# GpSimd loads an expert's first-tile number and waits for landed scatters ahead of its wait for the tile's output

**Profiler page.** The page is one execution under the profiler, slowest core; times in us unless marked ns, Lnnn a source line. Parts: engine busy times, 40 slices in busy tenths (PEclk is TensorE's granted clock), DMA queues, the critical chain, the costliest instruction groups (busy, mean ns, idle before and its releaser), DMA issues. The chain is left out here.

```text
span 1530.0 us, 30402 instructions
## 1 busy us (share of the span) xinstructions
PE 1339.4 (88%) x9298; PEld 902.8 (59%) x9298; DVE 995.6 (65%) x2781; ACT 755.4 (49%) x1577; POOL 612.5 (40%) x758
## 2 busy tenths in 40 slices
PE   3689999999999999999999679997729999999997
PEld 3345556655555556556554354554418887877875
DVE  6797887778777877787778467676634443443432
ACT  2356665665556555666566352121105555555543
POOL 1123322333233323332232221677754555555555
PEclk9799999999999999999999899999869999999999
DMA  9211221122112111221111021465434666665655
GB/s 276 66 59 57 69 66 63 64 67 67 64 60 69 63 62 65 67 67 63 62 65 44 31 74 37 159 221 179 155 132 75 104 96 96 101 99 93 98 87 74
DMA packets 134866, 134.60 MB, mean 88 GB/s; under 512 B 24128, under 2 KB 128320, under 8 KB 134720
## 3 DMA queue, kind: packets, MB, share of 16 engines
q1 hardware_dynamic: 108608, 96.96, 20.3%
q0 software_dynamic: 26112, 35.81, 13.9%
HBM read 34.49 MB, written 47.33 MB: 53 GB/s over the span
## 5 line engine op out<-in xcount | busy, mean ns | idle before, releaser
L418 ACT ACTIVATE PR<-logit 128x512 f32<-128x512 f32 x640 | 368.0, 607 | 321.7 <-PE logit L566 321.2
L671 DVE CUSTOM_DVE_ANT_0 score<-score,causal 128x384 f32<-128x384 f32 (+1 forms) x512 | 314.0, 638 | 127.9 <-PE score L542 125.9
L351 POOL TENSOR_SCALAR_AFFINE_SELECT PR<-PR 128x640 f32<-128x640 f32 (+2 forms) x384 | 173.0, 482 | 440.5 <-ACT PR L418 440.5
L542 PE MATMUL score<-KS,QS 96*128 96x128 bf16 (+3 forms) x1024 | 273.8, 307 | 12.9 <-DMA KS<-part 7.4
L566 PE MATMUL logit<-QS,KS 98*128 98x256 bf16 (+3 forms) x1024 | 241.8, 302 | 48.8 <-DMA QS<-nm 20.4
L1588 POOL DMA_INDIRECT out<-e_y,e_rows x136 | 211.7, 1557 | 177.0 <-issue 93.6
L1488 PE MATMUL e_pu<-ew_hi,e_xT 128*128 x544 | 194.5, 398 | 0.0
L1573 DVE TENSOR_TENSOR e_h<-e_gate,e_pu 128x256 f32<-128x256 f32 x136 | 57.3, 421 | 204.6 <-ACT e_gate L1558 197.2
L566 PEld LDWEIGHTS logit<-QS,KS 98*128 98x128 bf16 x1024 | 86.5, 98 | 142.4 <-ACT PR L418 81.6
L579 PE MATMUL opsum<-PR,V_sb 128*17 128x512 f32 (+3 forms) x2048 | 154.0, 442 | 2.0 <-issue 2.0
L542 PEld LDWEIGHTS score<-KS,QS 96*128 96x128 bf16 x1024 | 100.4, 98 | 84.5 <-issue 37.2
(11 more groups left out here) (161 smaller groups left out, 2313.7 us busy)
## 6 DMA issues: line engine op xcount, KB each, us to landing
QS<-part SPq DMA_DIRECT2D x384, 64.0 KB, 2.6
KS<-part SPq DMA_DIRECT2D x384, 64.0 KB, 2.6
e_rows<-sorted_rows SPq DMA_DIRECT2D x136, 129.0 KB, 2.5
out<-sums SPq DMA_DIRECT2D x16, 512.0 KB, 3.2
x_sb<-x SPq DMA_DIRECT2D x3, 2048.0 KB, 18.6
x_sb<-ew SPq DMA_DIRECT2D x12, 512.0 KB, 5.2
out<-e_y,e_rows POOLq DMA_INDIRECT x136, 3.9
x_sb<-x SPq DMA_DIRECT2D x4, 512.0 KB, 5.4
```

What stands on the lines that cost most here:

```text
L351: pool.affine_select(out=v, in_=v, compare_op=ALU.is_ge, fill=0.0, base=0, pattern=([[0, v.shape[1]]] if k < 2 else []) + [[1, P]], channe ...
L418: act.activation(PR[:, g % 2, k // 5, k % 5, :], logit[:, n % 2, :], ACT.Exp).then_inc(logit_free, 1)
L542: mm = pe.matmul(out, QS[0:ROWS1, h, qt * P:(qt + 1) * P], KS[0:ROWS1, h, 0:cols], start=True, stop=by_add)
L671: dve.tensor_tensor_reduce(out=score[:, n % 3, 0:cols], in0=score[:, n % 3, 0:cols], in1=causal[:, S - cols:S], scale=1.0, scalar=2 * MASK ...
```

**Old kernel.**

| | us |
|---|---|
| device time, median of 3 (lowest to highest) | 1535.38 (1535.04 to 1536.76) |
| the profiled execution, its span | 1531.74, 1530.0 |
| TensorE busy (all stages) | 1339.4 (88%) |
| GpSimd busy (all stages) | 612.5 (40%) |
| scatters of the expert stage: 136 starts, first to last | 1153.65 to 1523.17 |
| one scatter on GpSimd, median | 1.557 |
| a scatter from issue to landing, median | 3.9 |
| a load of a tile's rows from issue to landing, median | 2.5 |
| spacing of scatters that are late and follow each other (1235.75, 1237.61, 1239.47, 1241.33) | 1.86 |

**Computes.**

```python
x = x + attention(layernorm(x))                      # 16 heads of 16, causal
xf = layernorm(x).reshape(-1, 256)                   # 8192 tokens
scores = sigmoid(xf @ gate_w.T)
sel = top_k(scores + expert_bias, 2)                 # two experts for each token
# the 16384 (token, expert) rows, sorted by expert, each times its score
for e in range(8):
    h = silu(routed @ w1[e].T) * (routed @ w3[e].T)
    out_r += where(row is e's, h @ w2[e].T, 0)
out = shared.at[tok_idx].add(out_r * score)          # shared: a ninth expert for all
x = x + out
```

**Change tried.** For every tile but the first, the load of the expert's first-tile number and the wait on `done` come ahead of the wait on `y_ready`, which ScalarE raises when the tile's output is in `e_y`. Of the two increments of `passed` for each tile one remains, behind the wait on `done`; nothing waits for `passed`.

```diff
         for s in steps(pool):
             if t := tile(s, DOWN):
                 k = t.ring
+                if t.c:
+                    begins = pool.value_load(T.begins[0:1, t.c:t.c + 1], min_val=0, max_val=ST_TILES - 1)
+                    pool.wait_ge(done, begins + CREDIT)
+                    settle(pool, T.passed)
                 pool.wait_ge(y_ready, t.times(1, 1))
-                if t.c:
-
-                    settle(pool, T.passed)
-                    begins = pool.value_load(T.begins[0:1, bass.ds(t.times(1), 1)] if t.i is not None else T.begins[0:1, t.c:t.c + 1],
-                                             min_val=0, max_val=ST_TILES - 1)
-                    pool.wait_ge(done, begins + CREDIT)
-                settle(pool, T.passed)
                 pool.indirect_dma_start(out=out_dram[:, :],
                                         out_offset=bass.IndirectOffsetOnAxis(ap=rows[:, k, D:D + 1].bitcast(U32), axis=0),
                                         in_=y[:, k, :], in_offset=None, compute_op=ALU.add).then_inc(sent[k], 16)
```

**Forecast.** It took TensorE's 2.54 us per tile, delayed by the loop through the ring, as the expert stage's bound. Ordinary tiles 9 us, boundaries 4 and tail 0.9, together 14 us off 1535.38, gave 1521.5 us, between 1514 and 1529.

**Outcome.** Faster: a run takes 1.4% less time than it did.

| | before | after |
|---|---|---|
| device time, median (lowest to highest), us | 1535.81 (1535.04 to 1536.76) | 1513.1 (1509.24 to 1517.06) |
| ratio, 95% interval | | 0.9857 (0.9837 to 0.9876) |
| the profiled execution, its span, us | 1531.74, 1530.0 | 1512.41, 1510.7 |
| first and last eviction of the expert stage, us | 1152.30, 1520.00 | 1153.13, 1502.30 |
| from the first to the last eviction, us | 367.70 | 349.17 |

The two profiled spans differ by 19.3 us. Of that 18.53 us lie between the first and the last eviction, and 1.54 us behind the last one, whose scatter starts 1.16 instead of 2.70 us after it. The first eviction comes 0.83 us later than before, which takes that much back. So in these two executions the time came from the expert stage and from nowhere else.

What follows compares the result with a forecast made beforehand.

Steps and rivals of the forecast that it cites:

- The loop: Expert stage: four tiles of TensorE, 10.2 us, must cover scatter, landing, row load, product, eviction and next issue; late by 0.4 us.
- the 0.74 us called the scatter's own issue: Between eviction and scatter: the last 0.74 of the 1.50 us is the scatter's issue, not among the parts moved ahead.
- the 0.7 us that the prediction counted: Between eviction and scatter: settles, number load and passed wait move ahead of the eviction wait, taking about 0.7 us off each turn.
- the tail: Behind the last eviction of the expert stage: the change gains 0.9 us.
- The boundary term: Seven expert boundaries: the wait for landed scatters stays but begins up to 0.7 us earlier, gaining 4 us.
- The ordinary term: About 120 ordinary tiles of the expert stage: 0.10 us each is 12 us, 9 counted since single late loads remain.
- The wait for landed scatters: GpSimd at the seven expert boundaries: this wait stays, with a spacing of 5.05 instead of 2.54 us.
- The way to be slower: GpSimd's sequencer can't run the load beside the scatter: 3.06 us a tile, near 1590 us; chance of slower 0.03.

**Why the prediction was right in its mechanism and wrong in its size.**

**Main cause.** The kernel became 1.4% faster, 1535.81 to 1513.1 us, because a scatter now starts 0.28 instead of 1.51 us after ScalarE has evicted its tile's output (medians), with nothing left between the wait for that output and the scatter, and because that delay stood in a loop that the ring of eight slots closes: TensorE produces tile t only after transposing the rows of tile t+4, and these rows are loaded only after the scatter of tile t-4 has landed. With the ring lengthened to 17 slots the old order took 1507.74 us with its 1.50 us delay unchanged, and the new order 1505.56 us; from the first to the last eviction both took 341.0 us. So the delay costs next to nothing in itself; it costs through the ring.

**The loop was read rightly.** The prediction said that four tiles of TensorE, 10.2 us, just fail to cover a turn, and that a shorter delay turns into TensorE's time. TensorE's weight loads waited 43 times for rows between 1150 and 1500 us before and 8 times after, 31.6 and 8.7 us in all, and with 17 slots not once.

**The step that failed: the 0.74 us called the scatter's own issue, taken as staying behind the eviction.** The prediction split the 1.50 us into 0.76 us of load, wait and increments, which go, and 0.74 us of the scatter's issue, which stay. Most of the 0.74 us went too. In the new order nothing stands between the wait for the output and the scatter. The sequencer waits at the scatter itself, and goes on 0.05 us after the eviction; the engine starts 0.28 us after it. With one increment of a semaphore put back between the two, 0.02 us long in the trace, the delay was 0.80 us, the stage took 359.2 instead of 349.2 us from first to last eviction, and the kernel 1519.64 us. With a load put there instead, the sequencer spent 0.49 us on the scatter after that load, where it had gone on 0.05 us after the eviction. So each of the two instructions cost about 0.5 us beyond its own rows. Our reading is that about 0.5 us of the scatter's preparation passes ahead of the wait when the wait stands at the scatter, and behind it when another instruction stands between. The runs show the half microsecond; the profile has no row for a preparation, and what it consists of stays open. The old profile held a hint: its first tile, which has no load and one increment, still took 0.88 us from eviction to scatter. The prediction counted the increments by their own rows and did not ask what the removal of the last one was worth.

**What the forecast saving gave by itself.** The kernel with one increment put back saves 0.71 us of delay a tile, nearly the 0.7 us that the prediction counted. It took 0.9908 (0.9886 to 0.9931) of the old time; the forecast, 1521.5 of 1535.38 us, is 0.991. So the total was right for the saving that went into it, and the rest of the gain came with the 0.5 us that the prediction left behind the eviction. The total came out better than its terms: in that kernel's profiled execution (1527.82 us) they were 6.5 us for ordinary tiles, 2.0 for the steps behind boundaries and 1.1 for the tail, where 9, 4 and 0.9 had been forecast, so part of the agreement may be luck.

**The terms of the sum.** Saved per turn: 0.7 us forecast, 1.23 measured (1.51 less 0.28). From the steps between evictions, the eight steps at tiles 34, 51, 83, 84, 96, 110, 117 and 118, four or five tiles behind the waits at expert boundaries, gave 7.9 us (4 forecast); all other steps gave 10.6 us (9 forecast); the tail gave 1.54 us (0.9 forecast). That is 20.1 us, less 0.83 us by which the stage began later: 19.2 us, the difference of the two profiled executions up to the last scatter. The later start goes with the granted clock: TensorE began the stage's first transposes 0.28 us earlier than before (1142.28 against 1142.56), but its clock rose from 0.50 to 1.00 only at about 1149.9 instead of 1147.7 us. The boundary term was off the most. A turn with a boundary in it is late by more than the delay, so the whole 1.23 us can count there, which is argued and not tested; and about 1.5 of the 7.9 us are an estimate for one fall of the granted clock to 0.50 fewer (two in the stage before, one after), a term that the sum did not have. The ordinary term was the least wrong, since TensorE's own 2.54 us a tile caps it. The range ended at 1514, 0.9 us above the median; the runs after spread from 1509.24 to 1517.06.

**The wait for landed scatters stays, as forecast.** A boundary spacing is 4.87 instead of 5.05 us. That the wait is over early brings nothing by itself that the interval can tell from zero: with load and wait ahead of the output, but a second load of no use behind it, the delay was 1.27 us and the kernel took 1531.32 us, 0.9988 (0.9971 to 1.0005) of the old time.

**The way to be slower did not occur.** It was that the sequencer can't load beside a scatter at work, 3.06 us a tile. The load begins about 0.2 us before the scatter of the previous tile starts on the engine (1248.84 against 1249.07) and is over while that works; tiles that are not late follow at 2.54 us.

**What is left.** With eight slots the new order takes 349.2 us from first to last eviction, with 17 slots 341.0 us. Of these 8.2 us, 8.0 lie in the same eight steps: the boundary waits still come back through the ring four or five tiles later. About 1.7 of them are an estimate for the fall of the granted clock to 0.50 at 1457.1 us, which follows the longest of these waits; with 17 slots the clock stays at 1.00 through the stage.

On where the wait is, the Trainium skill, "DMA: Bandwidth & Descriptors", section "Anatomy of one DMA — SWDGE (gpsimd) path", says that "any semaphore wait happens on the issuing sequencer before dispatch". The trace agrees: in the new order the sequencer has no row from 1249.50 to 1251.38 us, and the eviction that it waits for ends at 1251.33 us.

**What to carry to other kernels.**

In a loop through a ring of buffers, count the turn (here scatter, landing, reload, product, eviction and the issue of the next scatter) against the work of as many tiles as lie in it; where it does not fit, a delay between a wait and what it releases costs the bottleneck engine time, and a longer ring can take that cost away (here 17 slots gave more than the change: 341.0 against 349.2 us for the stage). Put the wait that comes last directly ahead of the instruction that it guards, and everything that does not depend on it further ahead: here even a semaphore increment of 0.02 us between the wait and GpSimd's scatter put 0.52 us into each tile's delay. Where the profile puts an engine's idle time under "issue", subtract the end of the producing instruction from the start of the consuming one for the true delay. And where TensorE waits in such a loop, read its granted clock beside the waits: the longest ones in the kernel before and the kernel after came with stretches at 0.50.

**What the runs showed that was not expected.**

An increment of 0.02 us between a wait and a GpSimd scatter moved the scatter by 0.52 us (0.28 to 0.80 us), and one load of a register by 0.99 us (0.28 to 1.27 us), of which its own rows take 0.51 us. What is left is about half a microsecond both times.

The scatter of tile 113 starts late by more than its wait for landed scatters explains. In the kernel after the scatter before it has landed at 1447.13 and SyncE has passed that on at 1447.16; then the sequencer does 2.50 us of nothing that the profile shows before it goes on to the next tile's load. At the first boundary (tile 30) that time is 0.53 us. The kernel before has the same 2.50 us at 1463.30; with 17 slots the new order has 1.73 us. No run here took this apart, and it stays open. The chain of the kernel after, 1442 to 1452 us:

```profile
1443.08 4.05 DMA out<-e_y,e_rows
...
1447.14 0.02 SPq L1466
...
1447.18 0.02 POOLq L74
1447.20 2.50 issue
1449.70 0.29 POOLq L1581
```
